# ScalarE copies an even group's transposes one step earlier, ahead of that step's exponentials, in the first attention of a four-part kernel on eight cores

## The chip, the cores and the metric

The kernel runs on 8 cores of one Trainium2 chip. Each core works on its own two sequences of a batch of 16, and no data passes between cores. The time is the device time of the slowest core, in microseconds.

## The reference, cut to what matters

The model is a chain of four residual parts on x of shape (16, 256, 128), float32: a small attention, six layers of local attention with a feed-forward part, a state-space part, and two more layers of local attention with feed-forward. The change is in the first of them.

```python
x = L0_attn_x                                    # 2 sequences x 256 tokens x 128 on a core
h = layernorm(x)
q = h @ Wq + bq                                  # 16 heads of 8
lat = h @ Wl + bl                                # 32 latent columns
k, v = lat @ Wk + bk, lat @ Wv + bv
p = softmax(q @ k.T * 8**-0.5, axis=-1)          # for each head, 256 x 256, no mask
x = x + (p @ v) @ Wo + bo
x = x + L0_ffn(layernorm(x))                     # 6 layers
x = x + L1_attn(layernorm(x))                    # state space
x = x + L1_ffn(layernorm(x))                     # 2 layers
```

## The kernel before

A core has 512 tokens in four tiles of 128. In the first attention a tile's 16 heads are worked in 8 groups of two heads, so there are 32 groups, n = 0 to 31. A group has 128 queries against 256 keys for two heads: a bank of 128x512 in PSUM. Every engine runs its own written-out queue, with waits on semaphores, in steps of two groups (n = 0, 2, 4, ...).

TensorE, in step n: `a_scores(n)` computes the scores of groups n and n+1 (8 matmuls into two banks: `sc` for n = 0, 4, 8, ..., `proj` for n = 2, 6, 10, ...), once the exponentials of the groups that last used these banks are done. Then `a_turn(n-2)` and `a_turn(n-1)` transpose the probabilities of the two groups before, four transposes each: an even group goes into the bank `turn[0]`, an odd one into `turn[1]`. Each waits for its group's exponentials (semaphore `a_p`) and for the copy that empties its bank: `a_pT_st` for even groups, `a_pT_dve` for odd ones. In every other step `a_values(m)` follows, 64 matmuls over four groups that were copied earlier.

VectorE, in step n: `a_pT_odd(n-3)` copies an odd group's transposes out of `turn[1]`, `a_max(n)` and `a_max(n+1)` take the negated row maxima of the scores. Once per tile a reciprocal and a product (lines 954, 955) normalize.

ScalarE, in step n: `a_pT_even(n-4)` copies an even group's transposes out of `turn[0]` (line 674, through the helper `copy`) and `a_exp(n)`, `a_exp(n+1)` make four exponentials (line 691), two for each group. The exponentials wait for the maxima (`a_less`), and for the transposes of the group that last had their buffer of probabilities (there are four).

So the copy of an even group n-2, whose transposes TensorE makes in its step n, stands in ScalarE's queue behind the exponentials of groups n and n+1. TensorE's next transposes into `turn[0]`, those of group n in step n+2, wait for it:

```python
for n in range(0, T * A_GROUPS + 6, 2):
    if n < T * A_GROUPS:
        a_scores(n)
    if 2 <= n < T * A_GROUPS + 2:
        a_turn(n - 2)
        a_turn(n - 1)
    if n >= 8 and n % 4 == 0:
        a_values(n // 4 - 2)
```

After the stage come one projection, a normalization across all engines and then the layers, which follow each other without a break. Weights of the later layers are loaded by SyncE's queue as buffers come free.

Of the kernel before, what the change touches and what calls it, by code (L numbers as in the profile page):

```python
# [15 lines left out]
T = B * S // P  # L16
# [14 lines left out]
A_GROUPS = A_HEADS // 2  # L31
# [219 lines left out]
def build(nc, a, out):  # L251
    ctx = ExitStack()
    with ctx:
# [416 lines left out]
        def _(act):  # L670
            link = Chain(act, s.act_step)

            def copy(out_, in_):
                return act.activation(out_, in_, ACT.Copy)  # L674
# [11 lines left out]
            def a_exp(n):  # L686
                act.wait_ge(s.a_less, n + 1)
                if n >= NP_:
                    act.wait_ge(s.a_pt, n - NP_ + 1)
                for i in range(2):  # L690
                    last = act.activation(prob[n % NP_][:, i * S:(i + 1) * S], a_sc[n % A_BANKS][:, i * S:(i + 1) * S], ACT.Exp,
                                          bias=a_nmax[n % A_BANKS][:, i:i + 1])
                last.then_inc(s.a_p, 1)


            def a_pT_even(n):
                act.wait_ge(s.a_pt, n + 1)
                if n >= 8:
                    act.wait_ge(s.a_o_full, n // 4 - 1)
                copy(a_pT[n % 8], turn[0][:]).then_inc(s.a_pT_st, 1)  # L700

            for n in range(0, T * A_GROUPS + 4, 2):
                if n >= 4:
                    a_pT_even(n - 4)
                if n < T * A_GROUPS:
                    a_exp(n)
                    a_exp(n + 1)
# [173 lines left out]
        def _(dve):  # L881
# [190 lines left out]
            def layers(c):  # L1072
                QK = 2 * c.NQ

                def shift(n, _):
                    if n < B and c.guest == 1:
                        dve.wait_ge(s.x_ready, 2 + n)
                    if n >= B:
                        dve.wait_ge(c.xi_ready, n - B + 1)
                        dve.wait_ge(c.proj_full, (n - B + 1) * TS * c.J)  # L1080
                    dve.tensor_scalar(hT[0:64, n % B, PAD:PAD + S], seq(xi_all, n)[0:64, :], 1.0, None, ALU.mult).then_inc(c.h_top, 1)
# [64 lines left out]
                def residual(m, _):  # L1146
                    dve.wait_ge(c.wo_full, TS * (m + 1))
                    dve.tensor_tensor(seq(x1, m), acc[:, 0:S], seq(xi_all, m), ALU.add).then_inc(c.x1_ready, 1)
                    dve.wait_ge(c.x1_ready, m + 1)
                    dve.tensor_scalar(fT[0:64, m % B, 1:1 + S], seq(x1, m)[0:64, :], 1.0, None, ALU.mult).then_inc(c.h_top2, 1)  # L1150


                def ln_stats(m, _):
                    dve.wait_ge(c.ln_turned, m + 1)
                    for t in range(TS):
                        last = dve.bn_stats(ln_st[:, t, :], acc[:, t * P:(t + 1) * P])
                    link(last)
                    for t in range(TS):
                        last = dve.bn_aggr(ff_mv[:, t, :], ln_st[:, t, :])
                    last.then_inc(c.ln_stats, 1)  # L1160
# [563 lines left out]
```

## Time and profile before

| | us |
|---|---|
| median of 3 runs (lowest, highest) | 761.8 (758.13, 763.48) |
| the profiled execution | 762.19 |
| its span on the slowest core, core 7 | 760.2 |
| spans of the eight cores | 746.7 to 760.2 |
| TensorE busy on core 7 | 646.1 (85%) |
| VectorE, ScalarE, GpSimd busy | 508.0, 409.4, 412.8 |

The profile is of one execution. Its span runs from the first to the last instruction of a core, and the execution took 2.0 us more than that. Shares of busy time are means over all stages. The first attention is one stage of the span: the first exponentials start at 23.6 us on core 7 and the last reciprocal at 85.8 us.

### The profile page before, as it was taken

The numbers are of one execution on the slowest core, as the hardware profiler recorded it, in microseconds if no ns is written. First come the engines' busy times: TensorE is split into PE (matmuls) and PEld (weight loads), VectorE is DVE, ScalarE is ACT, GpSimd is POOL, SyncE is SP. The second block draws the span as 40 slices with busy tenths as digits, with TensorE's granted clock in tenths as the row PEclk, the third lists the DMA queues.
The fourth block names the chain that finished last, engine by engine and source line by source line (L and its number), as shares of the span: only waits on it lengthen the run. The fifth ranks groups of instructions, "written<-read, shape, count | busy, mean of one in ns | idle before, by whom it ended". The sixth has DMA issues, their size and how long they took to land.

```text
span 760.2 us, 24403 instructions; the slowest of 8 cores (746.7 to 760.2 us)
## 1 busy us (share of the span) xinstructions
PE 646.1 (85%) x10010; PEld 448.8 (59%) x10010; DVE 508.0 (67%) x1084; ACT 409.4 (54%) x743; POOL 412.8 (54%) x756
## 2 busy tenths in 40 slices
PE   3898568999898999978999998989988576999984
PEld 1676425666665666655666666566676454666663
DVE  2555547787867787857785877786665565675742
ACT  1546125575646575646564756564762443576652
POOL 3000158777766677756775776775611436557520
PEclk9699868999999999999999999999997597999997
DMA  6300051112221522141314131311102300000000
GB/s 124 116 3 2 4 178 34 49 44 73 70 67 31 141 51 86 51 121 30 108 50 123 43 95 36 101 46 37 52 23 81 93 1 1 1 2 1 1 2 14
DMA packets 32301, 41.52 MB, mean 55 GB/s; under 512 B 5912, under 2 KB 19264, under 8 KB 32192
## 3 DMA queue, kind: packets, MB, share of 16 engines
q1 hardware_dynamic: 32192, 39.97, 19.2%
q8 instruction: 80, 1.31, 0.7%
q14 instruction: 29, 0.24, 0.1%
HBM read 22.12 MB, written 0.26 MB: 29 GB/s over the span
## 4 chain that ended last, share of the span: by engine, by line
PE 66%; DVE 13%; ACT 6%; POOL 6%; issue 6%; DMA 1%; SPq 1%; POOLq 0%; DVEq 0%; ACTq 0%
PE proj L1207 20%; PE acc L1207 11%; PE sc L1207 10%; PE ops L1207 6%; PE turn L1207 5%; PE turn L1442 4%; PE turn L1545 3%; PE turn L1492 2%; DVE ssq L1092 2%; PE turn L1257 2%; DVE rcs L1099 2%; DVE rcs L1098 1%; POOL rcs L651 1%; PE acc L1211 1%; ACT oT L674 1%
## 5 line engine op out<-in xcount | busy, mean ns | idle before, releaser
L1207 PE MATMUL proj<-wqkv,hT 128*128 128x512 f32 x336 | 186.1, 645 | 9.1 <-DVE rcs L1099 7.6
L638 POOL TENSOR_TENSOR rcs<-rcs 128x512 f32<-128x512 f32 x112 | 142.1, 1273 | 85.5 <-DVE rcs L1099 84.4
L651 POOL TENSOR_TENSOR rcs<-rcs,inv 128x512 f32<-128x512 f32 x112 | 115.4, 1053 | 1.6
L1092 DVE TENSOR_REDUCE ssq<-region 128x8 f32<-128x512 f32 x112 | 75.8, 677 | 42.5 <-PE turn L1442 23.7
L776 ACT ACTIVATE region<-proj 128x512 f32<-128x512 f32 x112 | 66.9, 598 | 48.3 <-PE proj L1207 48.0
L1098 DVE TENSOR_TENSOR rcs<-proj,rots 128x512 f32<-128x512 f32 x112 | 76.2, 680 | 0.0
L1099 DVE TENSOR_TENSOR rcs<-proj,rots 128x512 f32<-128x512 f32 x112 | 76.2, 680 | 0.0
L1442 PEld LDWEIGHTS turn<-ident,rcs 128*128 128x128 f32 x448 | 52.9, 144 | 36.9 <-issue 18.2
L1442 PE MATMUL turn<-ident,rcs 128*128 128x128 f32 x448 | 67.3, 282 | 8.6 <-POOL rcs L651 8.6
L1207 PEld LDWEIGHTS proj<-wqkv,hT 128*128 128x128 f32 x336 | 55.4, 199 | 30.3 <-DVE rcs L1099 16.2
L674 ACT ACTIVATE oT<-turn 128x512 f32<-128x512 f32 x72 | 43.2, 600 | 52.2 <-PE turn L1545 51.3
L1207 PE MATMUL sc<-kT,region 64*32 64x64 f32 (+2 forms) x3392 | 54.6, 226 | 11.1 <-issue 11.1
L1207 PEld LDWEIGHTS acc<-oT,wo 128*128 128x128 f32 x448 | 54.3, 196 | 13.2 <-ACT oT L674 11.6
L1207 PEld LDWEIGHTS sc<-kT,region 64*32 64x32 f32 (+1 forms) x3392 | 50.0, 107 | 18.9 <-issue 17.5
L1207 PE MATMUL acc<-oT,wo 128*128 128x128 f32 x448 | 58.3, 284 | 2.0 <-ACT oT L674 1.5
L1207 PE MATMUL turn<-xnT,w 128*128 128x256 f32 (+1 forms) x192 | 53.2, 419 | 6.5 <-DVE region L1174 5.3
L563 POOL TENSOR_SCALAR rstd<-ln_mv 128x2 f32<-128x2 f32 (+1 forms) x6 | 1.2, 193 | 96.4 <-DVE ln_mv L890 84.0
L1207 PE MATMUL ops<-v_tile,pbuf 64*32 64x65 f32 (+1 forms) x576 | 48.2, 227 | 3.3 <-issue 3.1
L1207 PE MATMUL ops<-v_win,pbuf 64*32 64x65 f32 (+1 forms) x1216 | 46.8, 226 | 4.4 <-ACT pbuf L674 3.1
L1207 PEld LDWEIGHTS ops<-v_win,pbuf 64*32 64x32 f32 (+1 forms) x1216 | 37.2, 108 | 22.6 <-issue 14.3
L809 ACT ACTIVATE pbuf<-pbuf 128x512 f32<-128x512 f32 x64 | 38.8, 627 | 17.9 <-DVE pbuf L1112 11.4
L1207 PEld LDWEIGHTS turn<-xnT,w 128*128 128x128 f32 (+1 forms) x192 | 34.6, 193 | 19.5 <-issue 13.4
(272 smaller groups left out, 1363.4 us busy)
## 6 DMA issues: line engine op xcount, KB each, us to landing
v_win<-v_tile SPq DMA_DIRECT2D x96, 130.0 KB, 2.4
wqkv<-in_L0f_wqkv SPq DMA_DIRECT2D x18, 512.0 KB, 4.3
v_win<-v_tile SPq DMA_DIRECT2D x72, 65.0 KB, 2.1
wo<-in_L0f_wo SPq DMA_DIRECT2D x6, 512.0 KB, 7.8
w<-in_L0f_w SPq DMA_DIRECT2D x6, 341.0 KB
wqkv<-in_L1f_wqkv SPq DMA_DIRECT2D x6, 256.0 KB, 4.3
rows<-in_lb_rows SPq DMA_DIRECT2D x6, 128.0 KB, 5.7
w<-in_L0f_w SPq DMA_DIRECT2D x6, 128.0 KB
```

The source lines that it names most:

```text
L638: pool.tensor_tensor(rc[k % 4], rc[k % 4], rs[k % 4], ALU.add).then_inc(c.summed, 1)
L651: pool.tensor_tensor(v, v, f, ALU.mult).then_inc(c.roped, 1)
L674: return act.activation(out_, in_, ACT.Copy)
L776: act.activation(sq[k % 2], proj[(u * c.J + j) % 2][:], ACT.Square).then_inc(c.sq_ready, 1)
L809: act.activation(p, p, ACT.Exp).then_inc(c.p_ready, 1)
L1092: dve.tensor_reduce(ssq[:, u % 2, 8 * j:8 * j + 8], sq[k % 2].rearrange("p (h d) -> p h d", d=HD), AX_X, ALU.add).then_inc(c.sum_ready, 1)
L1098: dve.tensor_tensor(rc[k % 4].rearrange("p (h r d) -> p h r d", r=2, d=HD // 2), q, tab[0], ALU.mult)
L1099: dve.tensor_tensor(rs[k % 4].rearrange("p (h r d) -> p h r d", r=2, d=HD // 2), q[:, :, ::-1, :], tab[1], ALU.mult).then_inc(c.rotated, 1)
L1207: return pe.matmul(o, l, r, start=start, stop=stop, skip_group_check=True)
L1257: last = pe.transpose(turn[n % 2][:, i * P:(i + 1) * P], prob[n % NP_][:, i * P:(i + 1) * P], ident[:])
L1442: last = pe.transpose(turn[j % 2][:, i * P:(i + 1) * P], rc[(u * QK + j) % 4][:, i * P:(i + 1) * P], ident[:])
L1545: last = pe.transpose(turn[i % 2][:, r * P:(r + 1) * P], o_tok[t % 2][:, (4 * i + r) * P:(4 * i + r + 1) * P], ident[:])
```

## The change

ScalarE's copy of an even group moves one step of two groups forward in its queue. In step n it now copies group n-2, not n-4, and does so ahead of the exponentials of n and n+1. The loop ends one step earlier; the number of copies, 16, stays.

```diff
@@ -699,9 +699,9 @@
-            for n in range(0, T * A_GROUPS + 4, 2):
-                if n >= 4:
-                    a_pT_even(n - 4)
+            for n in range(0, T * A_GROUPS + 2, 2):
+                if n >= 2:
+                    a_pT_even(n - 2)
                 if n < T * A_GROUPS:
                     a_exp(n)
                     a_exp(n + 1)
```

ScalarE's queue before, at the start of the loop: groups 0 to 7. `pbuf0` to `pbuf3` are the four buffers of probabilities, `oT<-turn0` is the copy of an even group, and the brackets name the semaphores waited for (`s_a_pt`: transposes done, `s_a_less`: maxima done).

```order
10 L691 ACTIVATE pbuf2<-proj0,a_nmax2 128x256 [waits s_a_less]
11 L691 ACTIVATE pbuf2<-proj0,a_nmax2 128x256
12 L691 ACTIVATE pbuf3<-proj1,a_nmax3 128x256 [waits s_a_less]
13 L691 ACTIVATE pbuf3<-proj1,a_nmax3 128x256
14 L674 ACTIVATE oT<-turn0 128x512 [waits s_a_pt]
15 L691 ACTIVATE pbuf0<-sc0,a_nmax0 128x256 [waits s_a_pt,s_a_less]
```

The same place of the queue now. The copy of group 0 stands ahead of the exponentials of groups 2 and 3 (the proj pair), and the copy of group 2 ahead of those of groups 4 and 5, where the copy of group 0 had been.

```order
10 L674 ACTIVATE oT<-turn0 128x512 [waits s_a_pt]
11 L691 ACTIVATE pbuf2<-proj0,a_nmax2 128x256 [waits s_a_less]
12 L691 ACTIVATE pbuf2<-proj0,a_nmax2 128x256
13 L691 ACTIVATE pbuf3<-proj1,a_nmax3 128x256 [waits s_a_less]
14 L691 ACTIVATE pbuf3<-proj1,a_nmax3 128x256
15 L674 ACTIVATE oT<-turn0 128x512 [waits s_a_pt]
```

Every copy moved ahead of four exponentials. The queue of TensorE is the same before and after. Its rows for step 4 show who waits for the copy: scores of groups 4 and 5, then the transposes of group 2, which wait for the copy of group 0 (`s_a_pT_st`) and for the exponentials of group 2 (`s_a_p`), then those of group 3, which wait for VectorE's copy of group 1.

```order
21 L1207 MATMUL sc0<-rcs,region 128x256 [waits s_a_p]
22 L1207 MATMUL sc1<-rcs,region 128x256
23 L1207 MATMUL sc0<-rcs,region 128x256
24 L1207 MATMUL sc1<-rcs,region 128x256
25 L1257 MATMUL turn0<-ident,pbuf2 128x128 [waits s_a_pT_st,s_a_p]
26 L1257 MATMUL turn0<-ident,pbuf2 128x128 x3
27 L1257 MATMUL turn1<-ident,pbuf3 128x128 [waits s_a_pT_dve,s_a_p]
28 L1257 MATMUL turn1<-ident,pbuf3 128x128 x3
```

Nothing moved in these rows; the copy that row 25 waits for did. The queues of VectorE, GpSimd and SyncE are unchanged too.

## Rows read from the trace of the kernel before

**Rows 1.** The cores: span and mean granted TensorE clock.

```profile
core 0: 746.8 us, clock 0.945
...
core 5: 755.0 us, clock 0.941
...
core 7: 760.2 us, clock 0.933
```

**Rows 2.** Waits on core 7, 31 to 86 us: total us, times, longest us.

```profile
ACT pbuf L691 <- DVE a_nmax L940: 22.1, 10, 4.1
DVE a_nmax L940 <- PE proj L1207: 15.9, 7, 3.6
...
PE turn L1257 <- ACT oT L674: 6.4, 6, 1.9
```

**Rows 3.** Chain that ended last, 25 to 100 us, one period: start us, us.

```profile
54.38 1.09 PE proj L1207 x8
...
55.49 0.70 DVE a_nmax L940
...
57.79 0.49 ACT oT L674
58.29 0.14 issue
58.42 1.06 PE turn L1257 x8
...
61.37 1.09 PE proj L1207 x8
```

**Rows 4.** Timeline of core 7, 50 to 62 us: start us, us, then the instructions.

```profile
55.38 1.09 PE L1257 MATMUL turn<-ident,pbuf 128*128 128x128 f32 x8
...
56.22 1.57 ACT L691 ACTIVATE pbuf<-proj,a_nmax 128x256 f32<-128x256 f32 x4 [1.95 <-DVE a_nmax L940]
56.40 0.73 PEld L1207 LDWEIGHTS sc<-rcs,region 32*128 32x128 f32 x8 [0.17 <-issue]
56.40 1.13 PE L1207 MATMUL sc<-rcs,region 32*128 32x256 f32 x8
...
57.66 0.61 ACT L674 ACTIVATE oT<-turn 128x512 f32<-128x512 f32 x1
58.31 1.57 ACT L691 ACTIVATE pbuf<-sc,a_nmax 128x256 f32<-128x256 f32 x4
...
58.42 1.06 PE L1257 MATMUL turn<-ident,pbuf 128*128 128x128 f32 x8 [0.89 <-ACT oT L674]
```

**Rows 5.** The same chain at its start, exponentials just ended.

```profile
25.17 0.04 issue
25.22 0.66 PE turn L1257 x4
```

**Rows 6.** Timelines of ScalarE and TensorE at the stage's end, core 7.

```profile
77.18 1.57 ACT L691 ACTIVATE pbuf<-proj,a_nmax 128x256 f32<-128x256 f32 x4 [2.84 <-DVE a_nmax L940]
...
80.05 0.60 ACT L674 ACTIVATE oT<-turn 128x512 f32<-128x512 f32 x1 [0.81 <-PE turn L1257]
...
79.38 1.07 PE L1257 MATMUL turn<-ident,pbuf 128*128 128x128 f32 x8 [1.95 <-ACT oT L674]
```

**Rows 7.** Windows of core 7: busy us of each engine, granted clock, DMA share, GB/s.

```profile
31.00:39.00 8.00, 8.00 (x64) 6.03 (x64) 3.96 (x6) 4.12 (x10) 0.00 (x0) 0.50 0.01 2
40.00:80.00 40.00, 33.61 (x518) 26.15 (x511) 24.31 (x39) 22.63 (x55) 0.00 (x0) 1.00 0.01 2
80.60:84.00 3.40, 3.40 (x76) 3.40 (x72) 0.57 (x1) 0.04 (x1) 0.00 (x0) 0.53 0.02 5
```

**Rows 8.** Timeline of TensorE on core 7 at the lower clock.

```profile
29.36 2.08 PE L1207 MATMUL proj<-rcs,region 32*128 32x256 f32 x8
31.37 1.97 PE L1257 MATMUL turn<-ident,pbuf 128*128 128x128 f32 x8
```

**Rows 9.** The last reciprocal on VectorE, core 0, then core 7.

```profile
84.14 0.96 DVE L954 RECIPROCAL rcs<-acc 128x128 f32<-128x128 f32 x1 [2.97 <-PE acc L1207]
...
85.81 0.96 DVE L954 RECIPROCAL rcs<-acc 128x128 f32<-128x128 f32 x1 [4.64 <-PE acc L1207]
```

## The prediction

> **What bounds the kernel now.** I read the list of cores first, since the metric is the slowest core. In the profiled execution this is core 7: a span of 760.2 us, against 755.0 us for core 5 and 746.8 us for core 0 [rows 1]. The execution itself took 762.19 us, 2.0 us more than that span, and the median of the three runs is 761.8 us, 0.4 us below it. The change touches 16 copies in the first attention, which occupies about 24 to 86 us, so everything depends on whether that stage's chain goes through those copies, and on nothing after it giving the time back.
>
> Next I read the waits of that stretch. The row that matters is TensorE's: its transposes of probabilities (line 1257) waited 6 times, 6.4 us in all, 1.9 us at the longest, for ScalarE's copy at line 674 [rows 2]. ScalarE in its turn waited 22.1 us for the maxima and VectorE 15.9 us for scores [rows 2]; these engines ran ahead and had to wait for TensorE's next scores, so they are room, not loss. The chain that ended last then shows the shape of one wait [rows 3]. Scores of a proj pair end at 55.47, the maximum takes 0.70, four exponentials run from 56.22 to 57.79, the copy completes at 58.28, and 0.14 later eight transposes take 1.06. They end at 59.48 and the values start. This repeats every 6.98 us (scores at 54.38 and 61.37 [rows 3]), six times from 40 us to 80 us. The copy that stands in this chain has nothing to do with the exponentials it stands behind: its transposes had been finished since 56.47 (55.38 + 1.09 [rows 4]) at the latest. That is a queue order, not a dependency.
>
> **The change, part by part.** I follow one wait, with n the even group of a proj pair, so n = 10, 14, ... 30. TensorE's order is unchanged: scores n and n+1, transposes n-2 and n-1, scores n+2 and n+3, transposes n and n+1, values. ScalarE had exponentials n, n+1, then copy n-2; now it has copy n-2, then the exponentials.
>
> What is removed. Transposes n wait for copy n-2, which now lies before the exponentials. From the end of the four exponentials to the end of the pair of transposes the chain shows 0.49 (copy, from 57.79) + 0.14 (release, from 58.29) + 1.06 = 1.69 us [rows 3].
>
> What takes its place. The last exponential now releases transposes n+1 directly, and only four of them are left. The chain at 25.17 us shows such a release: 0.05 us between exponential and transposes, then 0.66 us for four of them [rows 5]. That is 0.71 us, so 0.98 us is won if the exponentials end when they did. If the release takes the 0.14 us seen behind a copy instead, 0.89 us.
>
> What is added. The exponentials now wait for transposes n-2 and for the copy. When the copy can start is seen in one place, at the end of the stage: transposes from 79.38, copy at 80.05, so 0.67 us [rows 6]. Transposes n-2 begin at 55.38, and as their eight take 1.09 instead of 1.06 I add 0.03: the copy starts at 56.08 [rows 4]. It takes 0.61 us [rows 4]. The exponentials start between 56.56 and 56.73 us. The early end assumes that they overlap the copy's tail by the 0.13 us with which a copy overlaps exponentials (56.22 + 1.57 = 57.79, copy at 57.66 [rows 4]); the late end takes no overlap and the 0.04 us gap between copy and exponentials (57.66 + 0.61 = 58.27, next at 58.31 [rows 4]), though there the exponential may have waited for its maximum. They started at 56.22, so the delay is 0.34 to 0.51 us. I take 0.36, near the early end, since the one undisturbed overlap of two ScalarE rows is the nearer case. A price for this overlap stands in the Trainium skill, "ScalarE: Activation LUTs", section What ACT_TABLE_LOAD costs: back-to-back ACTIVATEs overlap by about 93 ns. By that page alone the start would be 56.60 and the gain 3.6 us over the six places, where no overlap at all would leave 2.3 to 2.8 us. By that rule, the trace agrees where a copy follows exponentials (0.13 us [rows 4]); a copy with an exponential right behind it that waits for nothing else is not in it.
>
> Sum for one place: 0.98 - 0.36 = 0.62 us, bounds 0.89 - 0.51 = 0.38 and 0.98 - 0.34 = 0.64. I take **0.60 us**. Check of what is late next: transposes n could start when exponentials n are done, about 56.58 plus half of 1.57 and the overlap, some 57.4, but TensorE is busy with scores until 57.53 [rows 4], so they run 57.5 to 58.2, and transposes n+1 start at about 58.2. Hence nearly no idle TensorE is left: 0.89 us was there [rows 4], some 0.1 to 0.3 us stays. The second ScalarE step of the period (copy n, then exponentials n+2, n+3) would end near 60.3; before, it ended with the copy after exponentials from 58.31 to 59.88, at about 60.4 [rows 4]. Who needs it next are the transposes behind the next scores, at about 61.8: covered. VectorE keeps its order, and the 15.9 us that it waits for proj scores [rows 2] are its slack. TensorE's values need copies two steps back. No DMA is issued by this step and SyncE and GpSimd wait for none of these semaphores here, so no queue is passed but ScalarE's.
>
> How many places: six waits [rows 2], one of them the last, n = 30. There the wait was 1.95 us because no scores follow [rows 6], but its path is the same (exponentials end at 77.18 + 1.57 = 78.75, transposes start 0.63 later at 79.38 [rows 6], as they do at 58.42 behind 57.79), so it also gives 0.60. The first steps, up to 40 us, give nothing: at a granted clock of 0.50 (the 1.2 GHz level) TensorE is busy for all of 31 to 39 us [rows 7], eight transposes taking 1.97 us and eight score matmuls 2.08 [rows 8]. There the added wait is hidden: after the scores, four transposes (half of 1.97), copy 0.6 and exponentials 1.57 make 3.2 us, against 1.97 + 2.08 = 4.05 us of TensorE work before the next transposes [rows 8]. On six places **3.6 us** (bounds 2.3 and 3.8); removing all the 6.4 us of waiting is the ceiling and isn't reachable by this edit.
>
> From there on the work is a serial chain: normalization, first projection, layers. The weight loads that come next are released by the table computed after this stage's normalization, so they move with it. I count the gain in full: 762.2 - 3.6 = 758.6, or 758.2 against the median of the runs. There is one more term, for some cores only. On core 7 the clock fell to its lower level from 80.6 to 84 us [rows 7], right after TensorE's longest idle stretch, and the last reciprocal waited 4.64 us for the values, against 2.97 us on core 0, which met no such fall [rows 9]. That is 1.67 us; I saw it on cores 1 and 7 alone. With the change the idle stretch shrinks from 1.95 to about 1.0 us, about as long as those of 0.89 us that never cost the clock between 40 and 80 us [rows 4, 7], so I expect this fall to vanish; two cores of eight make it worth some tenths in the metric. I forecast **758.0 us**.
>
> The Trainium skill, "TensorE: Matmul & The Clock Gate", section HAM oscillation, says that TensorE waits recurring in a loop can throw its clock back every time. By that rule each of the five regular waits would already cost clock, and closing them would pay beyond their length. The granted clock of 1.00 from 40 to 80 us speaks against it [rows 7]; only the last, longest one bears it out. The kernel's time would be 762.2 - 3.6 - 1.7 = 756.9 us where the slowest core is one with the fall.
>
> **The rivals.** (a) *More than the sum*: the last values run at full clock on the core that sets the metric, and the idle time goes to its floor. That gives 762.2 - 3.6 - 1.7 = 756.9, with the upper bound of the sum 756.7, or 756.3 to 756.5 against the median. For it: core 7 was the slowest. Against: the other runs' slowest cores are unknown, and core 5 without that fall stands at 755.0, so at most part of it would show if core 7's other losses are luck. Chance 0.14.
> (b) *Nothing comes out*: the copy isn't what TensorE waits for last, or the shift only moves the work against the clock's steps, so that the slowest of eight cores lands where it was: 761.8. Cores that leave the stage within a few us differ later by over 10 us (core 0 leaves at 84.14 and spans 746.8, core 7 at 85.81 and 760.2 [rows 1, 9]), so this is real noise beside 3.6 us. Chance 0.10.
> (c) *Slower*: transposes n are in truth held by the exponentials n+1, which end 0.63 us ahead of them in rows 4, and not by the copy. Then the removed wait is worth nothing, and the copy's new place in front of the exponentials shifts each period by the delay of 0.34 to 0.51 us: six times 2.0 to 3.1 us, 763.8 to 764.9. More generally the edit turns to a loss where that delay exceeds 0.98 us, which a copy waiting on transposes at the lower clock would come near, with 1.0 instead of 0.66 us for the four. Against it: the code has transposes n wait for exponentials n alone, done about 0.7 us earlier, and 57.79 to 58.42 is just a copy plus a release. Chance 0.04.
>
> **How the numbers follow.** The reckoned case has 0.72: 758.0 to 759.5 by its bounds (2.3 to 3.8 us off 762.2, less 0.4). The three runs lie 3.7 us below to 1.7 us above their median, and this spread is laid on it: 754.3 to about 761. With (b) the range is **754.5 to 762.0**; case (c) and the outermost draws are left out. Within 1% is what a measurement of this kernel can't tell from no change. Faster by over 1% means under 754.2 us: only (a) with a lucky draw, 0.07. Slower by over 1% means above 769.4: 0.02. The rest is 0.91.
>
> **What would show it.** In the profile after: the period in the stretch of full clock falls from 6.98 to about 6.4 us. The row of transposes waiting for the copy goes, and short waits for exponentials of 0.1 to 0.3 us and one of about 1.0 us at the end stand in its place. Exponentials of a proj pair start 1.1 to 1.3 us behind the scores' end instead of 0.75, released by the transposes or behind the copy. The last reciprocal on core 0 starts at about 80.5 instead of 84.14. Wrong would be: the period unchanged; exponentials starting later than 1.3 us; the early steps at the lower clock showing idle TensorE; or a stage that is shorter by 3.6 us with the later layers longer by as much.

## The result and the profile after

The changed kernel took 756.49 us as the median of 15 runs, the kernel before 758.5 us beside it. The ratio is 0.9952, with a 95% interval of 0.9929 to 0.9974: 3.6 us less, somewhere between 2.0 and 5.4. The two medians lie only 2.0 us apart; an execution can also fall into a second, slower state of the chip, and the ratio compares the others alone. A second series on another occasion gave 0.9959 (0.9938 to 0.9980). The time lies in the forecast range, on the side that was called, and within 1% of the kernel before. The kernel before, 761.8 us in the three runs known to the forecast, is 758.5 us in fifteen.

The profiled execution took 757.12 us. Its slowest core is core 6; the cores answer to [rows 1].

```profile
core 0: 746.1 us, clock 0.943
...
core 6: 755.0 us, clock 0.944
core 7: 752.8 us, clock 0.948
```

The waits of core 6 in 31 to 86 us answer to [rows 2] (total us, times, longest us).

```profile
ACT oT L674 <- PE turn L1257: 20.5, 9, 4.1
DVE a_nmax L940 <- PE proj L1207: 16.1, 7, 4.0
...
PE turn L1257 <- DVE oT L948: 1.8, 3, 0.6
...
PE turn L1257 <- ACT pbuf L691: 1.0, 1, 1.0
```

The wait for ScalarE's copy, 6.4 us in six places, is gone. ScalarE now waits for transposes where it had waited for maxima. TensorE's 1.0 us of waiting for exponentials at the end of the stage was foreseen. The other of the two TensorE rows was not: in three places TensorE waits 0.6 us for VectorE's copy of the odd group.

The chain that ended last on core 6 shows two periods, one of each kind. It answers to [rows 3] (start us, us).

```profile
56.10 1.06 PE proj L1207 x8
57.16 0.60 PE turn L1257 x4
...
57.78 0.02 ACT oT L674
...
58.63 1.22 ACT pbuf L691 x3
59.85 0.04 issue
59.89 0.66 PE turn L1257 x4
60.55 1.88 PE acc L1207 x64
62.43 1.08 PE proj L1207 x8
...
64.15 0.68 DVE a_nmax L940
64.83 0.88 DVE rcs L954
...
65.94 0.69 DVE oT L948
66.63 0.14 issue
66.77 0.63 PE turn L1257 x4
67.39 1.88 PE ops L1207 x64
69.28 1.06 PE proj L1207 x8
```

From 56.10 the chain runs as forecast: scores, four transposes, copy, exponentials, the last four transposes. That period takes 6.33 us instead of 6.98. From 62.43 it goes through VectorE: maxima, the reciprocal and product that normalize a tile (1.1 us, 64.83 to 65.94), then the odd group's copy, which was queued behind them, then the transposes into the bank that this copy empties. That period takes 6.85 us. The two kinds alternate on all eight cores, since a tile is two periods long and is normalized once.

ScalarE's timeline shows the added wait, against [rows 4].

```profile
57.78 0.60 ACT L674 ACTIVATE oT<-turn 128x512 f32<-128x512 f32 x1 [2.14 <-PE turn L1257]
58.28 1.56 ACT L691 ACTIVATE pbuf<-proj,a_nmax 128x256 f32<-128x256 f32 x4
59.87 0.60 ACT L674 ACTIVATE oT<-turn 128x512 f32<-128x512 f32 x1
60.36 1.56 ACT L691 ACTIVATE pbuf<-sc,a_nmax 128x256 f32<-128x256 f32 x4
```

The exponentials start 0.50 us behind the copy's start, so the copy's last 0.10 us lies under them. The Trainium skill, "ScalarE: Activation LUTs", section What ACT_TABLE_LOAD costs, gives about 93 ns for such an overlap; the trace agrees.

Where did the time go behind the stage? The last reciprocal ends the stage, and the first exponential of the layers' probabilities (line 809) ends the stretch of normalization and first projection behind it. I read both on every core. The columns are means over the eight cores of one profiled execution, in us; the last one is the sum of the two before it.

| kernel | stage | stretch behind it | both |
|---|---|---|---|
| before | 61.45 | 36.17 | 97.6 |
| before, second profile (the control below) | 62.07 | 36.83 | 98.9 |
| changed | 58.80 | 37.29 | 96.1 |
| changed, second profile | 58.55 | 36.93 | 95.5 |

The stage is some 3 us shorter on the mean, and some 0.6 us comes back in the stretch behind. That leaves 2.5 us. That is inside the interval of the measured 3.6 us, and no more than that can be said of the rest: from line 809 on, the eight cores of one profile differ among themselves by 7 to 14 us in these four profiles.

### The profile page after: what moved, and what is told of

It is laid out like the page before. It is cut to its first block, busy times and chain, and to the rows that moved or that the text cites. A ratio compares the mean times of both kernels' runs of the same rounds, so it can differ in the third digit from the quotient of the medians.

```text
span 755.0 us, 24395 instructions; the slowest of 8 cores (738.7 to 755.0 us)
## 1 busy us (share of the span) xinstructions
PE 648.5 (86%) x10002; PEld 449.0 (59%) x10010; DVE 511.9 (68%) x1084; ACT 409.7 (54%) x743; POOL 413.2 (55%) x756
## 4 chain that ended last, share of the span: by engine, by line
PE 64%; DVE 16%; issue 6%; POOL 6%; ACT 6%; DMA 1%; SPq 0%; POOLq 0%; DVEq 0%; ACTq 0%
PE proj L1207 20%; PE acc L1207 10%; PE sc L1207 10%; PE ops L1207 6%; PE turn L1442 4%; PE turn L1207 4%; PE turn L1545 3%; PE turn L1492 2%; DVE ssq L1092 2%; PE turn L1257 2%; DVE rcs L1098 2%; DVE rcs L1099 2%; POOL rcs L651 1%; PE acc L1211 1%; PE turn L1519 1%
## 5 line engine op out<-in xcount | busy, mean ns | idle before, releaser
L1207 PE MATMUL proj<-wqkv,hT 128*128 128x512 f32 x336 | 188.4, 653 | 8.9 <-DVE rcs L1099 7.1
L563 POOL TENSOR_SCALAR rstd<-ln_mv 128x2 f32<-128x2 f32 (+1 forms) x6 | 1.2, 194 | 95.5 <-DVE ln_mv L890 82.9
```

Of the source, the lines that this page charges most:

```text
L1207: return pe.matmul(o, l, r, start=start, stop=stop, skip_group_check=True)
```

## The experiments

All runs are of all eight cores. Ratios are to the kernel before, timed on the same chip.

| run | ratio (95% interval) | periods, us | stage, stretch, both (means, us) |
|---|---|---|---|
| changed kernel again | 0.9959 (0.9938 to 0.9980) | 6.33, 6.85 | 58.55, 36.93, 95.5 |
| E1 normalization later | 0.9956 (0.9938 to 0.9975) | 6.33 | 56.87, 37.55, 94.4 |
| E2 normalization later, alone | 0.9962 (0.9942 to 0.9983) | 6.98 | 61.86, 36.55, 98.4 |
| E2 again | 0.9997 (0.9974 to 1.0020) | 6.98 | 62.08, 36.64, 98.7 |
| E3 only proj steps | one run, 758.68 us | 6.33, 6.85 | 58.44, 37.30, 95.7 |
| E4 only sc steps | one run, 760.73 us | 6.98 | 61.87, 36.45, 98.3 |
| E5 last place as before | one run, 757.23 us | 6.33, 6.85 | 59.84, 36.72, 96.6 |
| E6 copy between the groups | one run, 757.72 us | 6.48, 6.85 | 59.53, 37.97, 97.5 |
| E7 before with filler | 0.9971 (0.9951 to 0.9991) | 6.98 | 62.05, 35.26, 97.3 |
| E8 changed with filler | 0.9899 (0.9862 to 0.9936) | 6.33, 6.85 | 58.30, 34.93, 93.2 |
| E9 E1 with filler | 0.9889 (0.9854 to 0.9925) | 6.33 | 56.76, 35.70, 92.5 |
| control: before itself | 0.9999 (0.9971 to 1.0028) | 6.98 | 62.07, 36.83, 98.9 |

**E1, the normalization one step later.** It goes behind the odd copy that it had stood in front of.

```diff
-                if n >= A_GROUPS + 6 and n % A_GROUPS == 6:
-                    a_norm(n // A_GROUPS - 1)
+                if n >= 2 * A_GROUPS and n % A_GROUPS == 0:
+                    a_norm(n // A_GROUPS - 2)
```

> The changed kernel with one more edit: VectorE's normalization of a tile (reciprocal and product, 1.2 us) stands one step of two groups later in its queue, behind the odd copy that it had stood in front of. Theory A (in three of the six places the gain went into the wait for VectorE's odd copy, which the normalization holds up): all six periods take 6.33 us, 3 x 0.52 = 1.6 us less than the changed kernel; first exponentials to last reciprocal about 56.5 us on a core whose clock changes little, instead of 58.05; time about 5 us (0.7%) below the kernel before. Theory B (those three places are slow for another reason, the bank of values or the scores): the long periods stay at 6.85 and the stage at 58.05.

All periods now take 6.33 us. The chain of the slowest core, its score rows alone:

```profile
42.78 1.06 PE proj L1207 x8
...
49.11 1.06 PE proj L1207 x8
...
55.45 1.06 PE proj L1207 x8
...
61.79 1.06 PE proj L1207 x8
```

The stage fell to 56.5 us on the quickest core, as expected. So the long periods came from VectorE's queue. The forecast of the whole, 0.7%, did not come: the ratio can't be told from the changed kernel's. The stretch behind the stage took 37.55 us, the longest but one of the study.

**The changed kernel again** served as the standard beside E1.

> The changed kernel unchanged, beside the others on the same chip. Both theories: 2.0 to 5.4 us under the kernel before (0.9929 to 0.9974 of it). The stage from first exponential to last reciprocal should again be 2.4 us shorter than before at equal clock. If the clock's fall in the last values is tied to the long idle stretch ahead of them, none of the eight cores shows it; if it is chance, one or two do (4.6 instead of 2.97 us of waiting).

The stage and the periods are the same, and none of the eight cores shows the clock's fall.

**E2, the normalization moved alone**, on the kernel before.

> The kernel before with VectorE's normalization one step later and ScalarE's order untouched. Theory A (before the change VectorE's odd copy is not what TensorE waits for, and becomes it only by the change): nothing, periods 6.98 us and the time within 0.2% of the kernel before. Theory B (the normalization costs by itself): three periods shorten by up to 0.5 us, 1.5 us in all.

Its periods are 6.98 us, and TensorE still waits for the copy:

```profile
PE turn L1257 <- ACT oT L674: 6.4, 6, 1.9
```

By the trace theory A holds: VectorE's queue is covered before the change and becomes the bound through it. The ratio contradicted this, though, 0.9962 with an interval that excludes 1. I therefore ran the control and E2 once more.

> The kernel before itself, timed as if it were a changed one. It says how far a ratio can lie from 1 with no change at all: the run with VectorE's normalization moved alone gave 0.9962 (0.9942 to 0.9983) with a stage that wasn't shorter. If that was noise of the measurement, this control may lie as far from 1; if it lies within 0.1% of 1, the normalization moved alone has an effect outside the stage that stays unexplained.

> The kernel before with VectorE's normalization moved alone, once more, since its first ratio, 0.9962, had no shorter stage beside it and the control gave 0.9999 (0.9971 to 1.0028). If the first ratio was noise, this one lies within 0.3% of 1. If the edit has an effect outside the stage, it lies near 0.996 again.

The control gave 0.9999 and E2's second series 0.9997. The first ratio was most likely noise, and the interval of a single series can be too narrow here. Differences of 0.3% between single series carry nothing in this document. The changed kernel's own gain rests on two series that agree, 0.9952 and 0.9959, and on the shorter stage.

**E3 and E4, one part of the change at a time.** In E3 only the copies of the proj steps go ahead of the exponentials; E4 is the complement.

```diff
             for n in range(0, T * A_GROUPS + 2, 2):
-                if n >= 2:
+                if n % 4 == 2:
                     a_pT_even(n - 2)
                 if n < T * A_GROUPS:
                     a_exp(n)
                     a_exp(n + 1)
+                if n >= 4 and n % 4 == 0:
+                    a_pT_even(n - 2)
```

> Only the copies in the steps of proj pairs stand ahead of the exponentials; in the steps of sc pairs the copy of the group n-2 stands behind them. Theory A (the wait sits in one step of two, where TensorE has no values to do between scores and transposes): the periods are those of the changed kernel, 6.33 and 6.85 us. Theory B (both copies matter): periods between these and 6.98, with new waits of transposes for the copy in the other step.

> The complement of the run before: only the copies in the steps of sc pairs stand ahead of the exponentials; in proj steps the copy of group n-2 stands behind the exponentials, where it stood in the kernel before. Theory A (only the proj step's copy was waited for): periods of 6.98 us as before the change, and 6.4 us of transposes waiting for the copy again. Theory B: periods shorter than 6.98.

E3 has the changed kernel's periods, E4 the old ones and in its waits the old row:

```profile
PE turn L1259 <- ACT oT L674: 6.4, 6, 1.9
```

All of the effect on the stage sits in the eight copies of the proj steps; the other eight could stay.

**E5, the last place as before.** The last proj step keeps the old order.

```diff
-                if n >= 2:
+                if n >= 2 and n != T * A_GROUPS - 2:
                     a_pT_even(n - 2)
                 if n < T * A_GROUPS:
                     a_exp(n)
                     a_exp(n + 1)
+                if n == T * A_GROUPS - 2:
+                    a_pT_even(n - 2)
```

> The changed kernel, but the last proj step keeps the old order: exponentials 30 and 31, then copy 28. TensorE's idle stretch at the stage's end is back at 1.9 us. Theory A (the clock's fall in the last values follows from that stretch): one or two of the eight cores show the fall, about 1.6 us each, as in the kernel before. Theory B (it is chance): no core shows it. At equal clock the stage is 0.1 us longer than the changed kernel's, since the last place had won 0.13 us only.

Five of the eight cores show the fall, where one or two were expected. Core 4, TensorE's last transposes and VectorE's last reciprocal:

```profile
78.00 1.12 PE L1259 MATMUL turn<-ident,pbuf 128*128 128x128 f32 x8 [1.95 <-ACT oT L674]
...
84.38 0.96 DVE L956 RECIPROCAL rcs<-acc 128x128 f32<-128x128 f32 x1 [4.53 <-PE acc L1209]
```

The idle stretch of 1.95 us is back, and the reciprocal waits 4.53 us, not 2.97. Over the whole study, the seven profiles of kernels with the 1.95 us stretch (before, control, E2 twice, E4, E5, E7) show a longer wait at the last reciprocal on 32 of 56 cores. The seven without it show one on none of 56. Since E5 differs from the changed kernel in this place alone, the stretch brings the fall, though not on every core. On the three cores of E5 without the fall the stage takes 58.22 to 58.42 us.

**E6, the copy between the exponentials of group n and of group n+1.**

```diff
             for n in range(0, T * A_GROUPS + 2, 2):
-                if n >= 2:
-                    a_pT_even(n - 2)
                 if n < T * A_GROUPS:
                     a_exp(n)
+                if n >= 2:
+                    a_pT_even(n - 2)
+                if n < T * A_GROUPS:
                     a_exp(n + 1)
```

> The copy stands between the two exponentials of group n and the two of group n+1. If the price of the change is the delay of the exponentials by transposes and copy (0.33 us), here group n is not delayed and group n+1 by the copy alone, 0.48 us: periods without a normalization take 6.33 + 0.15 = 6.48 us. If transposes n were the limit, they start earlier and the period shortens below 6.33. In the periods with a normalization 6.85 us or a little less, as VectorE holds them.

The chain's score rows:

```profile
49.98 1.09 PE proj L1208 x8
...
56.82 1.09 PE proj L1208 x8
...
63.31 1.09 PE proj L1208 x8
...
70.15 1.09 PE proj L1208 x8
```

The short periods take 6.49 us and the long ones 6.84. The delay of the last exponential is what the new order costs, to 0.01 us.

**E7, E8 and E9, filler for TensorE.** Forty transposes of the identity go into a bank that nobody reads then. They are extra work and change no result. E7 is the kernel before with them, E8 the changed kernel, and E9 is E1 with them.

```diff
+            def fill(k):
+                for _ in range(k):
+                    pe.transpose(sc[1][:, 0:P], ident[:], ident[:])
+
             def finish(done):
+                fill(8)
                 pe.wait_ge(s.xT_ready, done)
                 turn_tiles(turn[0], lambda t: xT[:, t * P:(t + 1) * P]).then_inc(s.e_turned, 1)
+                fill(24)
                 pe.wait_ge(s.e_ready, 2 * done)
                 turn_tiles(turn[1], lambda t: ln_h[:, t, :]).then_inc(s.e_back, 1)
+                fill(8)
```

> The kernel before, with 40 transposes of the identity into an unused bank put in front of, between and behind TensorE's own transposes of the normalization that follows the stage (8, 24 and 8; work that nothing reads). Theory A (part of what the stage wins is given back because the clock is lower for longer in the stretch after it): the clock stays up there and the stretch from the last reciprocal to the first exponential of the layers takes 1 to 2 us less than 35.65. Theory B (the stretch isn't limited by TensorE's clock): it takes 35.65 us or, where the fillers come in the way, up to 2 us more.

> The changed kernel with the same 40 transposes. Theory A: the stretch behind the stage takes as long as in the kernel before with these transposes, within 0.3 us, so that the stage's 2.4 us come through in full. Theory B: it stays at 36.6 to 37.9 us.

> The changed kernel with VectorE's normalization one step later and with the 40 transposes. Theory A: all that the stage has won, 4 us, arrives at the first exponential of the layers, 5 to 6 us ahead of the kernel before with the clock's fall gone; time 0.994 or less of the kernel before, the fastest of the study. Theory B: no more than the same kernel without the transposes (0.9956).

The windows below run from the last reciprocal to the first exponential of the layers. The columns are those of [rows 7]: window, us, busy us of TensorE, its weight loads, VectorE, ScalarE and GpSimd, then the granted clock, DMA share and GB/s. The kernel before, core 0 (no fall in the last values) and core 7 (with it):

```profile
84.14:119.79 35.65, 22.32 (x188) 9.28 (x188) 22.99 (x47) 8.42 (x15) 20.01 (x34) 0.81 0.31 97
...
85.81:123.96 38.15, 24.78 (x188) 10.99 (x188) 22.97 (x47) 8.46 (x16) 20.17 (x34) 0.73 0.29 91
```

The changed kernel, cores 0 and 6:

```profile
82.49:119.12 36.63, 23.86 (x188) 9.77 (x188) 22.88 (x47) 8.42 (x15) 20.05 (x34) 0.77 0.30 94
...
84.27:122.13 37.86, 25.65 (x188) 11.06 (x188) 22.89 (x47) 8.23 (x15) 20.27 (x34) 0.68 0.30 91
```

The changed kernel's second profile, core 1:

```profile
82.98:119.58 36.60, 22.39 (x188) 9.47 (x188) 22.89 (x47) 8.42 (x15) 20.01 (x34) 0.81 0.32 95
```

The changed kernel with filler, cores 6 and 2:

```profile
85.40:119.65 34.25, 22.98 (x228) 12.60 (x228) 22.90 (x47) 8.42 (x16) 20.01 (x34) 1.00 0.33 101
...
82.58:118.12 35.54, 28.26 (x228) 14.73 (x228) 22.98 (x47) 8.34 (x16) 20.26 (x34) 0.81 0.34 97
```

VectorE, ScalarE and GpSimd do the same work to 0.3 us in all seven. What differs is the granted clock, 0.68 to 1.00, and with it the length, 37.86 to 34.25 us. The mean clock isn't all of it: at 0.81 core 0 of the kernel before took 35.65 us and this core of the changed one 36.60, so it seems to count on which instructions the low part falls. The filler doesn't hold the clock up everywhere. In E8 three cores kept 1.00 (34.24 to 34.25 us), two had 0.90 and three 0.81. In E7 seven had 0.95 and one 0.81, and their mean of 35.26 us is only 0.4 us under the 35.65 us of a core of the kernel before without the fall, where 1 to 2 us were expected.

With filler the stretch takes 35.26 us in E7 and 34.93 us in E8, so it is not longer in the changed kernel, and the difference between the two kernels up to the layers is 97.3 - 93.2 = 4.1 us, where it was 2.5 us without. Nearly all of it is the stage's gain, which then comes through whole. As ratios, 0.9899 to 0.9971 is 0.9928, or 5.5 us; by the two intervals I estimate this as 2 to 9 us, from ten runs of E7 and four of E8. E7 alone gained 0.3% (0.1 to 0.5), no more than the spread between series seen above. E9 had the lowest time of the study, 750.41 us beside 759.26 (six runs), and its interval lies under both of the changed kernel's. It can't be told from E8: its stage is 1.5 us shorter than E8's, and 0.8 us of that comes back in a longer stretch.

## Why the prediction came out, point by point

**The wait and its cause: right.** The chain's copy was a matter of queue order. E4 kept the wait and had 6.98 us; E3 removed it in the proj steps alone and had the whole effect. Rival (c), in which exponentials n+1 hold transposes n and the edit only adds delay, is refuted by the same pair. The early steps at the lower clock gained nothing, as forecast: the first two periods of core 3 take 18.61 us before and 18.62 us after.

**The price of one place: right to 0.05 us.** Forecast 0.60 us, measured 6.98 - 6.33 = 0.65 us in the places where the reckoning applies. The overlap of copy and exponentials was 0.10 us, not 0.13, and E6 confirmed the delay as the cost.

**The number of places: wrong.** The step that failed is the check of what is late next. I wrote that VectorE keeps its order and that its 15.9 us of waiting for proj scores are its slack. That is a sum over a queue, and the wait comes ahead of the maxima; behind them, in every second proj step, stand 1.1 us of normalization and then the odd copy that transposes n+1 need. In the kernel before, that copy was done before TensorE asked, so no wait showed. Once ScalarE's copy was out of the way, it was last. The three places with it gave 0.13 us, so the six together 3 x 0.65 + 3 x 0.13 = 2.3 us and not 3.6. Core 3, whose early periods are alike in both profiles and which had no fall of the clock, shows it: its stage went from 60.51 to 58.16 us. The last reciprocal of core 0, forecast at about 80.5 us, started at 82.49. E1 showed the cause by taking it away, and E2 shows that VectorE's order cost nothing while ScalarE's copy was last.

**The clock's fall in the last values: right in kind, too small in size.** I put two cores of eight and some tenths, 0.2 us in the forecast. In other executions of the old order it is four to six of eight. It costs up to 1.7 us in the stage. Over the sixteen cores of the kernel before and its control the added wait at the last reciprocal is 0.6 us on the mean, and all of it went. With 2.3 us by the periods this makes 2.9 of the 3.1 us by which the stage is shorter on the mean; the rest isn't traced. In the five profiles that keep the old order and have no filler, the cores with the fall also took longer for the stretch behind the stage, 37.13 to 38.19 us against 35.65 to 35.69 us.

The prediction also applied the Trainium skill, "TensorE: Matmul & The Clock Gate", section HAM oscillation, to its five regular waits of 0.89 us. The case told there is one of waits for DMA, several times as long. That the clock stayed at 1.00 across the short ones is therefore neither for nor against it.

**The gain is counted in full: wrong.** A core without the fall took 35.65 to 35.68 us for the stretch behind the stage before, and 36.6 to 37.9 us after. With TensorE kept busier, in E7 and E8, the changed kernel's stretch isn't the longer one: the clock, and not a queue or a transfer, takes the time back. The Trainium skill, "TensorE: Matmul & The Clock Gate", section What's actually happening, says that the chip's look at TensorE's activity runs free and doesn't start with the kernel, so the point of change varies. In the traces cores with the same order of work differ accordingly, 36.63 and 37.86 us above.

The profiles show what the stretch goes with: the time from the last reciprocal to the clock's next fall. Over the 88 cores of the eleven profiles without filler, this time is 3.6 to 4.1 us on 20 cores, and all 20 took 35.65 to 35.69 us; it is shorter or longer on the other 68, and none of them took less than 36.59 us. Of the 20, 19 have the old order, and one is core 6 of E5, which has the new one in five of its six places. A fall after 4.2 us cost the same with the new order as with the old, 37.15 us on core 0 of E1 and 37.17 us on core 4 of the control. In the columns of [rows 7], E5 core 6, E1 core 0 and control core 4:

```profile
84.39:120.06 35.67, 22.30 (x188) 9.26 (x188) 22.98 (x47) 8.43 (x16) 20.04 (x34) 0.81 0.31 97
...
79.72:116.87 37.15, 23.09 (x188) 10.51 (x188) 22.94 (x47) 8.39 (x16) 20.18 (x34) 0.77 0.30 93
...
87.08:124.25 37.17, 23.13 (x188) 10.55 (x188) 22.96 (x47) 8.43 (x15) 20.17 (x34) 0.77 0.31 93
```

So the length goes with where the stage's end lies against the clock's fall, and not with the kernel. Why none of the changed kernel's sixteen cores met the cheap delay isn't shown; I did not vary the end alone.

**The sum: close, in part by luck.** The forecast was 3.8 us under the median of its runs, and the measured ratio gives 3.6. The terms don't add up to that: the places gave 2.3 us where 3.6 stood, the clock's fall 0.6 where 0.2 stood, and the stretch behind, put at nothing, took 0.6 back. By the means over the cores it is 2.5 us in all up to the layers, so the last 1.1 us of agreement is luck within an interval of 2.0 to 5.4 us. The time of 758.0 us came near 756.49 only because the three runs it started from were high: from 758.5 us the same reckoning gives 754.7. Rival (a), some 5.3 us, lies at the edge of the interval and isn't excluded by the times; the 2.5 us of the traces speak against it.

**A note on rival (b).** Noise of the slowest of eight cores was the right worry: a single series had one edit without effect at 0.9962.

## What to carry to other kernels

When a wait is to be removed from a loop, list for each place of the loop what else the waiting instruction needs and when that arrives, place by place; idle time summed over an engine isn't slack in the place that counts. Here every second period had one more item in VectorE's queue, and it took 1.6 of the 3.9 us that six undisturbed places would have given. A stage's gain can be lost again in the next, lightly loaded one through TensorE's clock; reading the granted clock between two fixed instructions, and once giving TensorE filler there, shows whether this is so.

## What the runs showed of the hardware

- An idle stretch of TensorE of 1.95 us between bursts was followed by a lower clock in the next few us on 32 of 56 cores; stretches of 0.98 to 1.22 us in the same place on none of 56.
- From last reciprocal to first exponential of the layers the same instructions took 34.25 us at a granted clock of 1.00, with filler added, and 37.86 us at 0.68. Forty transposes that nobody reads shortened it by 0.9 to 1.6 us in the kernel before (35.26 against 36.17 and 36.83) and by 2.0 to 2.4 us in the changed one (34.93 against 36.93 and 37.29), on the mean of the cores.
- An ACTIVATE from PSUM directly behind another with all its operands ready started 0.49 to 0.50 us after it, though each copy takes 0.60 us.
- Of the measurement: a 95% interval from one series of seven runs was 0.9942 to 0.9983 for an edit whose second series gave 0.9997.
